# The order of two sets of SyncE transfers in the slots of the first and last attention

**Profile.** The page is one execution under the profiler, slowest core; times in us unless marked ns, Lnnn a source line. Parts: engine busy times, 40 slices in busy tenths (PEclk is TensorE's granted clock), DMA queues, the critical chain, the costliest instruction groups (busy, mean ns, idle before and its releaser), DMA issues. The chain is left out here.

```text
span 1569.2 us, 26892 instructions
## 1 busy us (share of the span) xinstructions
PE 1274.0 (81%) x10017; PEld 696.6 (44%) x10017; DVE 879.6 (56%) x2261; ACT 636.3 (41%) x1318; POOL 529.0 (34%) x616
## 2 busy tenths in 40 slices
PE   3996999886978857998997976683995899899498
PEld 2672333333665534555543642432672233333277
DVE  4056566642144557778644457794037888782305
ACT  1321455441323124665552224150334577665043
POOL 5653012112330067888420001125553022121443
PEclk9996799877987988999898988695996699997699
DMA  6622422102720027665516300002342221210244
GB/s 131 153 81 82 106 73 72 39 11 62 205 87 10 1 61 206 198 186 159 151 38 87 49 7 0 0 14 87 100 134 72 69 70 35 71 33 10 82 118 121
DMA packets 147500, 128.44 MB, mean 82 GB/s; under 512 B 19101, under 2 KB 133161, under 8 KB 147376
## 3 DMA queue, kind: packets, MB, share of 16 engines
q1 hardware_dynamic: 138432, 114.08, 26.8%
q0 software_dynamic: 6304, 11.37, 2.2%
q10 hardware_dynamic: 2640, 1.36, 0.6%
HBM read 79.80 MB, written 47.69 MB: 81 GB/s over the span
## 5 line engine op out<-in xcount | busy, mean ns | idle before, releaser
L2455 DVE TENSOR_REDUCE att_maxima<-psum 128x2 f32<-128x1024 f32 (+3 forms) x384 | 354.9, 950 | 146.3 <-PE psum L2105 68.7
L2336 ACT ACTIVATE att_probs<-psum 128x512 f32<-128x512 f32 (+1 forms) x640 | 321.6, 555 | 242.0 <-PE psum L2143 100.9
L108 POOL TENSOR_TENSOR rstd<-var_eps,neg_half 128x4 f32<-128x4 f32 x44 | 45.1, 1025 | 495.3 <-DVE var_eps L99 495.1
L2124 PE MATMUL psum<-att_queries,att_keys 50*128 50x512 bf16 (+3 forms) x512 | 133.2, 377 | 27.9 <-ACT att_probs L2336 14.0
L1045 POOL DMA_INDIRECT returned<-moe_out,moe_slot_tokens x101 | 101.9, 1009 | 118.5 <-DVE moe_out L973 92.3
L839 ACT ACTIVATE moe_hidden<-psum,moe_b 128x320 f32<-128x320 f32 (+1 forms) x128 | 77.8, 607 | 125.7 <-PE psum L752 124.0
L172 PE MATMUL psum<-ident,normalised_rows 128*128 128x128 f32 x192 | 43.8, 370 | 98.3 <-DVE normalised_rows L117 82.7
L759 PE MATMUL psum<-moe_w,moe_hidden 128*128 128x128 f32 (+1 forms) x784 | 109.5, 286 | 0.0
L2085 PE MATMUL psum<-att_keys,att_queries 48*128 48x512 bf16 (+3 forms) x512 | 95.7, 390 | 15.4 <-DVE att_maxima L2455 14.7
L2176 PE MATMUL psum<-att_probs,att_values 128*32 128x512 f32 (+3 forms) x1024 | 104.3, 484 | 0.8 <-ACT att_context_t L2343 0.8
L752 PE MATMUL psum<-moe_slot_columns,moe_w 128*128 128x320 f32 (+1 forms) x256 | 96.5, 520 | 2.9 <-ACT moe_slot_columns L834 2.9
(11 more groups left out here) (296 smaller groups left out, 2249.5 us busy)
## 6 DMA issues: line engine op xcount, KB each, us to landing
score_terms<-att_parts SPq DMA_DIRECT2D x44, 384.0 KB, 2.9
moe_w<-l_w SPq DMA_DIRECT2D x64, 256.0 KB
moe_back<-returned SPq DMA_DIRECT2D x24, 256.0 KB, 4.2
att_queries<-score_terms SPq DMA_DIRECT2D x64, 96.0 KB
att_keys<-score_terms SPq DMA_DIRECT2D x64, 96.0 KB
att_queries<-score_terms SPq DMA_DIRECT2D x16, 384.0 KB, 4.2
att_keys<-score_terms SPq DMA_DIRECT2D x16, 384.0 KB, 5.6
dispatched<-untaken SPq DMA_DIRECT2D x2, 2064.0 KB, 24.7
```

Source lines behind the costliest of these rows:

```text
L2124: mm = nc.tensor.matmul(dst, k_op[half, i, p, key], q_op[half, i, p, query], start=c0 == 0, stop=kind == 3, skip_group_check=True)
L2336: nc.scalar.activation(probs[:, G % 2, 2 * p + r, unit_at[u]:unit_at[u] + w], g.psum[:, cols_bank + r, 0:w], ACT.Exp).then_inc(probs_ready, 1)
L2455: ins = nc.vector.tensor_reduce(maxima[:, G % 2, t, 2 * p:2 * p + 2], g.psum[:, rows_bank(k):rows_bank(k) + 2, c0:c0 + w], axis=AX, op=ALU ...
```

**Old kernel.**

| what | value |
|---|---|
| time, median of 3 runs | 1566.44 us (1557.66 to 1587.38) |
| the profiled execution, time | 1570.94 us |
| the profiled execution, span | 1569.2 us |
| TensorE busy, matmuls | 1274.0 us (81%) |
| VectorE busy | 879.6 us (56%) |
| ScalarE busy | 636.3 us (41%) |
| mean granted TensorE clock | 0.873 |
| SyncE waits for the end of the columns, first attention | 35.1 us in 9 waits |
| SyncE waits for the transposed maxima, first attention | 17.6 us in 5 waits |

**Task.**

```python
B, T, C = x.shape                       # 4, 512, 128
qkv = (x @ qkv_w.T + qkv_b).reshape(B, T, 3, H, D)
q, k, v = (qkv[0], qkv[1], qkv[2])      # after a transpose
att = jnp.einsum('bhtd,bhsd->bhts', q, k) / np.sqrt(D)
att = att + bias[None]
att = jnp.where(causal[None, None], -jnp.inf, att)
att = jax.nn.softmax(att, axis=-1)
out = jnp.einsum('bhts,bhsd->bhtd', att, v)
```

**Patch.** In the two attentions with `split` true, SyncE issues the maxima's eight transfers of a slot ahead of the slot's four operand loads. The middle attention keeps its order. Nothing else differs; no transfer, wait or instruction is added or removed.

```diff
             for n, b, q in slots():
+                if split and 0 <= n + 1 < NG:
+                    load_maxima(n + 1)
                 if (1 if split else 0) <= n + 3 < NG:
                     load_operands(n + 3)
-                if 0 <= n + 1 < NG:
+                if not split and 0 <= n + 1 < NG:
                     load_maxima(n + 1)
                 if not split and 0 <= n + 4 < NG:
                     write_parts(n + 4)
```

**Forecast.** TensorE was taken to set the pace inside both attentions, its matmuls waiting for operands and maxima. Terms 4.4 + 2 + 6 + 6 - 3 = 15 us on 1566, part perhaps absorbed, gave 1579 us, range 1565 to 1595.

**Outcome.** The edit cost 2.0% of the run time.

| kernel | median of 10 runs | ratio to before |
|---|---|---|
| before | 1567.24 us (1557.66 to 1587.38) | |
| changed | 1595.93 us (1593.09 to 1608.62) | 1.0203, 95% interval 1.0164 to 1.0242 |

The change made the kernel about 2% slower: 28.7 us by the medians, 32 us by the ratio (0.0203 x 1567; its interval is 26 to 38 us, and leaves open on which side of 2% it lies). A run more than 1.5% above the fastest of its kernel counts as slow and is left out of the ratios. The two profiled executions have spans of 1569.2 and 1586.8 us, 17.6 us apart. That is less than the runs differ: the profiled execution of the changed kernel, at 1588.51 us, was faster than all ten timed ones.

What follows compares the result with a forecast made beforehand.

Steps and rivals of the forecast that it cites:

- the mechanism: In both split attentions, operand transfers go about 5.4 us later, though maxima and operands are both wanted at the next slot's start.
- When the loads land: Inside both attentions, operands land 5.4 + 5.9 = 11.3 us after the transpose: 1.5 us late in the first, 0.7 in the last.
- The waits at the two starts: Start of each attention: late operands cost 4.4 us in the first and an estimated 2 us in the last.
- The slots inside: Inside the attentions: four slots of 1.5 us (6 us) and eight of 0.7 us (6 us) late; longer first-attention slots hide it.
- part of the sum to be absorbed: Of the 15 us sum, part may be absorbed where VectorE or ScalarE ends the wait, so 1579 us.
- The gain: First attention: TensorE's 1.7 us wait for maxima goes, and a little beside it, 3 us in all.
- The stated way to over 2% slower: Operands land 1 us later than read in all 32 slots: 32 us less the slack, 1604 us; chance of over 2% slower 0.09.

Runs made afterwards that it cites:

- half the delay: Four of the eight maxima transfers ahead of the operand loads, four behind, in both attentions, against the kernel before: 1569.11 us, ratio 1.0035.

**Why the prediction was wrong.**

Forecast was 1579 us, at most 1595; measured were 1595.93 us, a ratio of 1.0203 (1.0164 to 1.0242). The direction and the mechanism were right, the size was less than half.

**The main cause.** SyncE issues the four operand loads of a slot 5.4 us later, behind the eight maxima transfers, and TensorE then stands idle until they land: 14.1 us in the first attention and 9.4 us in the last, where there had been 0.5 and 0. With a fifth operand buffer under the same changed order, so that each load has one slot more, these waits were gone and so was the loss, within its interval: 1567.15 us, ratio 1.0020 (0.9986 to 1.0053). The Trainium skill, "DMA: Bandwidth & Descriptors", Rules for kernel authors, says for overlap with compute: "Issue the DMA early, do compute, wait on its semaphore late". The runs agree, 1.0203 with the loads issued late and 1.0020 with them a slot earlier.

**When the loads land: right.** The forecast put the landing 11.3 us behind the transpose; the traces show 11.5 to 11.9 us to the matmul that needs it.

**The waits at the two starts: right as waits, probably over-charged as time.** Forecast were 4.4 and 2 us, measured 4.6 and 3.0 us. But a kernel with the changed order in those two slots alone took 1571.99 us, a ratio of 1.0013 (0.9968 to 1.0058), 2 us with an interval of -5 to 9. In its trace the slot behind the first wait took 10.6 us where it had taken 13.3, so part of the wait came back.

**The slots inside: the step that failed.** The forecast counted twelve late slots, 12 us, at the price of their own length, expected longer slots to hide the rest, and expected part of the sum to be absorbed. The waits were longer: 15.9 us in 13 such slots of the changed kernel. With the old order kept at the two starts and the changed one in all other slots they were 20.7 us. That kernel took 1596.55 us, a ratio of 1.0150 (1.0059 to 1.0241), that is 23.5 us (9 to 38) in place of the 12 us. By these figures nothing of the waits was absorbed, and there were more of them. The whole change cost 26 to 38 us, more than the 23.5 us of waits for loads in its one trace, so the price was above their length as well, if that trace is typical. The parts alone don't show where: in the first attention alone 12.3 us of waits cost 20.6 us (1.0132, interval 1.0067 to 1.0197, 10 to 31 us), in the last alone 9.6 us cost 6.4 us (1.0041, interval 1.0006 to 1.0076, 1 to 12 us).

**Why a wait can cost more than its length.** The granted TensorE clock stood at 1.00 while TensorE waited 2.52 us for loads. Right behind the wait it fell to 0.50, 1.2 GHz, and was back at 1.00 only 8 us later; that slot took 17.68 us against 12.69 before. The Trainium skill, "TensorE: Matmul & The Clock Gate", Part 1, says that "the default state is throttled, and activity releases the throttle". This trace agrees, with 0.50 behind 2.52 us of idling. The same slot took 17.3 and 17.4 us in the two other kernels with a wait of 2.2 to 2.3 us there, and 12.7 us in three of the four others, which have none there (14.0 us, at a clock of 0.88, in the kernel with four of the eight maxima transfers ahead). But not every wait did this: one of 1.24 us in the last attention left its slot at 13.4 us and a clock of 1.00, as before.

**How much of the loss this explains stays open.** In the traces the first attention grew by 15.0 us: 11.8 us more idle time of TensorE and 3.3 us more busy time. The last grew by 0.8 us: 6.5 us more idle time, and less busy time at a higher clock (0.91 against 0.89). So the two traces place 15.8 us in the attentions, with 18.3 us more idle and 2.5 us less busy time, and 17.6 us in the whole span, while the runs differ by 29 to 32 us. The other 11 to 14 us are in no trace. The three kernels with five or more waits inside the first attention ran at a median granted clock of 0.867 to 0.870, all others at 0.875 to 0.878. As an estimate: over 24 runs of the kernel before, a straight line gives 1.0 us for each 0.001 of clock (1.6 us over 13 other runs), so the 0.011 between the changed kernel and the one before would go with 11 to 18 us. But the fall from 0.87 to 0.83 in the first attention, over some 200 of 1590 us, lowers the mean of the whole kernel by only about 0.005. So the fall of the clock behind a wait is shown, in one slot; that it carries the rest of the loss is argued, and where the rest falls is not known.

**The gain: over-sized by a little.** Forecast were 3 us; TensorE's waits for maxima in the first attention, 1.7 us, are gone, and no run prices them apart.

**The stated way to over 2% slower** was loads that land 1 us later than read, in all 32 slots. In the slots shown they landed 0.2 to 0.6 us later, and TensorE waited for them in 15 slots. The slow time came from more waits inside and from their price instead. The 1604 us given for that way doesn't follow from its terms, as the slack in it has no size.

**What to carry to other kernels.**

Before a queue's order is changed, write down for every transfer when it is issued, when it lands and when it is wanted, and look at the shortest slot: here the old order had a few microseconds to spare, half the delay was nearly free (1.0035), and the whole delay was not (1.0203). An idle time of the bounding engine may be given back or may cost more than its length: the waits at the two starts, 8.2 us, cost 2 us (-5 to 9), all waits together, 23.5 us, cost 26 to 38 us. If two sets of transfers share one deadline, a further buffer that moves one deadline by a slot settled here what the order of issue did not.

**What the runs showed of the hardware.**

A wait of 2.5 us in a stretch of full clock was followed by about 7 us in which the granted clock was below full, at 0.50 for most of it. A wait of 4.6 us at the start of the attention, where the clock stood at 0.50 already, was followed by a faster slot (granted clock 0.91 against 0.74 in the same slot before), so the longest wait was not the dearest. And one profiled execution may mislead on a whole kernel: the two spans differ by 17.6 us, the runs by 29 to 32. Both the time and the mean granted clock of a kernel vary from run to run (0.860 to 0.871 in the changed one).
